# Mask and maximum of attention scores as two operations over a bank, fewer idle matmuls, and a new order on all engines

## The diff under test

The mask and the maximum become two VectorE operations over a whole bank, in both attentions. The masked maximum is now kept negated by the reduction, the exponential no longer has a scale of -1, and it waits for a new semaphore, `maxed`.

```diff
-def masked_lowest(nc, out, lowest, bank, masks, g, j):
-    kind = 2 if (g, j) == (0, 0) else j % 2
-    for u in range(QUAD):
-        ins = nc.vector.tensor_tensor_reduce(out[:, u, :], bank[:, u * P:(u + 1) * P], masks[:, kind, :], -1.0, -NEG,
-                                             ALU.add, ALU.min, lowest[:, u:u + 1])
-    return ins
+def add_mask(nc, out, bank, masks, g, j):
+    return nc.vector.tensor_tensor(out[:], bank[:].rearrange("p (u q) -> p u q", u=QUAD), window_mask(masks, g, j), ALU.add)
...
                 def exps(at, j, k):
-                    act.wait_ge(masked, at.after(8, 2 * j + k + 1))
+                    act.wait_ge(maxed, at.after(8, 2 * j + k + 1))
                     for u in range(QUAD):
                         last = nc.scalar.activation(E[j % 2][k][:, u, :], Sm[k][:, u, :], ACT.Exp,
-                                                    bias=negmax[:, k, u:u + 1], scale=-1.0,
+                                                    bias=negmax[:, k, u:u + 1],
                                                     accum_out=sums[:, j % 2, k, u:u + 1])
...
-                    masked_lowest(nc, Sm[k], negmax[:, k, :], scoreB[k], masks, at.g, j).then_inc(masked, 1)
+                    add_mask(nc, Sm[k], scoreB[k], masks, at.g, j).then_inc(masked, 1)
+
+                def lowest(at, j, k):
+                    dve.wait_ge(masked, at.after(8, 2 * j + k + 1))
+                    nc.vector.tensor_reduce(negmax[:, k, :], Sm[k][:], AX.X, ALU.max, negate=True).then_inc(maxed, 1)
```

```diff
                 fill(At(0), "x", 0)
-                idle(At(0))
...
-                idle(At(1))
...
-                idle(At(2))
...
-                keep_busy(nc, spare, ident, 8)
...
-                idle(LAST)
...
-                keep_busy(nc, spare, ident, 8)
                 keep_busy(nc, spare, ident, 14)
                 mix(LAST, 3, 1)
                 project(LAST, 3, 0)
                 project(LAST, 3, 1)
-                keep_busy(nc, spare, ident, 14)
+                idle(LAST)
...
-                keep_busy(nc, spare, ident, 6)
-                keep_busy(nc, spare, ident, 8)
                 keep_busy(nc, spare, ident, 8)
...
-                keep_busy(nc, spare, ident, 8)
...
-                keep_busy(nc, spare, ident, 8)
-                keep_busy(nc, spare, ident, 8)
-                keep_busy(nc, spare, ident, 8)
-                keep_busy(nc, spare, ident, 8)
```

The lists of calls of TensorE, VectorE, ScalarE and GpSimd stand in a new order in both attentions and in the last layer. On VectorE, other calls often stand between an add (`maximum` or `mask_scores`) and its `lowest`, as here near the start of the first attention:

```diff
                 maximum(At(0), 0, 0, first=True)
                 maximum(At(0), 0, 1, first=True)
+                lowest(At(0), 0, 0)
                 fill(At(0), "v", 1)
+                lowest(At(0), 0, 1)
                 fill(At(0), "v", 2)
                 inverse(At(0), 0, 0)
-                inverse(At(0), 0, 1)
+                low(7)
                 fill(At(0), "v", 3)
                 fill(At(1), "x", 0)
                 low(8)
                 maximum(At(0), 1, 0)
+                lowest(At(0), 1, 0)
+                inverse(At(0), 0, 1)
                 maximum(At(0), 1, 1)
+                lowest(At(0), 1, 1)
```

More of the change, by code:

```diff
@@ L561, in _ @@
                 probs_out(At(1), 0, 1)
+                fill(At(2), "x", 0)
+                ffn.step_sizes(act, 0, 0)
                 exps(At(1), 1, 1)
                 fill(At(2), "q", 0)
+                exps(At(1), 2, 0)
+                fill(At(2), "q", 1)
+                fill(At(2), "q", 2)
+                phases.sines(act)
                 attention_high(At(1), 0, 0)
                 attention_high(At(1), 0, 1)
-                fill(At(2), "q", 1)
+                fill(At(2), "q", 3)
@@ L718, in _ @@
                 low(1)
+                others.vector(dve)
                 low(2)
@@ L739, in _ @@
                 maximum(At(0), 1, 0)
+                lowest(At(0), 1, 0)
+                inverse(At(0), 0, 1)
                 maximum(At(0), 1, 1)
+                lowest(At(0), 1, 1)
                 phases.angles(dve)
+                inverse(At(0), 1, 0)
+                maximum(At(0), 2, 0)
+                lowest(At(0), 2, 0)
                 phases.turns_off(dve, 0)
-                inverse(At(0), 1, 0)
-                phases.turns_off(dve, 1)
+                maximum(At(0), 2, 1)
+                lowest(At(0), 2, 1)
                 fill(At(1), "k", 0)
-                maximum(At(0), 2, 0)
+                fill(At(1), "k", 1)
                 inverse(At(0), 1, 1)
-                maximum(At(0), 2, 1)
-                fill(At(1), "k", 1)
-                fill(At(1), "k", 2)
                 maximum(At(0), 3, 0)
@@ L762, in _ @@
                 inverse(At(0), 3, 0)
-                ffn.scales(dve, 0)
-                residual(At(0), 0)
-                maximum(At(1), 0, 0)
-                inverse(At(0), 3, 1)
-                maximum(At(1), 0, 1)
-                fill(At(1), "v", 1)
+                maximum(At(1), 0, 0)
+                lowest(At(1), 0, 0)
+                maximum(At(1), 0, 1)
+                inverse(At(0), 3, 1)
+                lowest(At(1), 0, 1)
+                residual(At(0), 0)
+                ffn.scales(dve, 0)
@@ L769, in _ @@
+                inverse(At(1), 0, 0)
+                phases.turns_off(dve, 2)
+                maximum(At(1), 1, 0)
                 attention_low(At(0), 2, 0)
                 attention_low(At(0), 2, 1)
-                inverse(At(1), 0, 0)
+                fill(At(1), "v", 0)
+                maximum(At(1), 1, 1)
+                attention_low(At(0), 3, 0)
+                fill(At(1), "v", 1)
                 inverse(At(1), 0, 1)
                 fill(At(1), "v", 2)
-                attention_low(At(0), 3, 0)
@@ L775, in _ @@
-                maximum(At(1), 1, 0)
+                lowest(At(1), 1, 0)
+                fill(At(1), "v", 3)
+                statistics(At(0), 0)
+                lowest(At(1), 1, 1)
+                maximum(At(1), 2, 0)
                 attention_low(At(0), 3, 1)
-                fill(At(1), "v", 3)
-                maximum(At(1), 1, 1)
                 fill(At(2), "x", 0)
+                ffn.rounds(dve, 0, 0)
+                lowest(At(1), 2, 0)
+                phases.within_half_turn(dve)
@@ L780, in _ @@
+                maximum(At(1), 2, 1)
                 residual(At(0), 1)
-                ffn.rounds(dve, 0, 0)
+                inverse(At(1), 1, 0)
+                ffn.scales(dve, 1)
+                inverse(At(1), 1, 1)
                 ffn.rounds(dve, 0, 1)
-                maximum(At(1), 2, 0)
-                inverse(At(1), 1, 0)
-                maximum(At(1), 2, 1)
-                inverse(At(1), 1, 1)
-                statistics(At(0), 0)
+                inverse(At(1), 2, 0)
+                attention_low(At(1), 0, 0)
@@ L821, in _ @@
-                attention_low(At(1), 3, 0)
-                attention_low(At(1), 3, 1)
-                fill(At(2), "v", 3)
-                fill(At(3), "x", 0)
-                ffn.rounds(dve, 0, 2)
-                ffn.rounds(dve, 0, 3)
-                inverse(At(2), 0, 1)
+                attention_low(At(1), 3, 0)
+                fill(At(3), "x", 0)
+                attention_low(At(1), 3, 1)
+                maximum(At(2), 2, 0)
+                lowest(At(2), 2, 0)
+                maximum(At(2), 2, 1)
@@ L828, in _ @@
+                normalise(At(1), 0)
+                ffn.rounds(dve, 1, 0)
+                ffn.rounds(dve, 1, 1)
+                residual(At(1), 1)
                 inverse(At(2), 1, 0)
+                statistics(At(1), 1)
                 ffn.scales(dve, 2)
-                maximum(At(2), 2, 0)
-                maximum(At(2), 2, 1)
-                residual(At(1), 1)
-                statistics(At(1), 1)
                 inverse(At(2), 1, 1)
                 maximum(At(2), 3, 0)
-                ffn.rounds(dve, 1, 0)
+                lowest(At(2), 2, 1)
@@ L837, in _ @@
+                lowest(At(2), 3, 0)
+                fill(At(3), "k", 0)
+                fill(At(3), "k", 1)
                 inverse(At(2), 2, 0)
+                maximum(At(2), 3, 1)
+                fill(At(3), "k", 2)
                 inverse(At(2), 2, 1)
                 attention_low(At(2), 0, 0)
-                fill(At(3), "k", 0)
                 attention_low(At(2), 0, 1)
-                fill(At(3), "k", 1)
-                maximum(At(2), 3, 1)
+                fill(At(3), "k", 3)
+                ffn.rounds(dve, 1, 2)
@@ L853, in _ @@
                 residual(At(2), 0)
+                inverse(At(2), 3, 1)
                 fill(At(3), "v", 0)
+                inverse(At(3), 0, 0)
+                maximum(At(3), 1, 0)
+                lowest(At(3), 1, 0)
+                attention_low(At(2), 2, 0)
+                maximum(At(3), 1, 1)
+                lowest(At(3), 1, 1)
                 fill(At(3), "v", 1)
-                inverse(At(2), 3, 1)
-                inverse(At(3), 0, 0)
+                phases.lows(dve)
+                attention_low(At(2), 2, 1)
@@ L858, in _ @@
                 inverse(At(3), 0, 1)
-                maximum(At(3), 1, 0)
```

(190 more changed lines are left out.)

817 lines of the change are left out of this document (402 added, 415 removed).

## The program it belongs to

```python
# both attentions: 16 heads, window W = 64, a query sees 2 * W = 128 keys
scores = einsum('bnqd,bnkd->bnqk', qb, kw)
scores = where(mask, scores, neg)
out = einsum('bnqk,bnkd->bnqd', softmax(scores, axis=-1), vw)

x = _layernorm(x + _L0_attn_ref(x, w_qkv, w_out))          # first attention
x = _layernorm(x + _L0_ffn_ref(x, theta, phi, ...))        # sqrt((x cos)^2 + (x sin)^2)
x = _layernorm(x + _L1_attn_ref(x, wq, wk, wv, ...))       # local window + latent attention, gated
x = _layernorm(x + _L1_ffn_ref(x, w_gate, w_up, w_down))   # values rounded to FP4 blocks
```

## Where the time went without the edit

| | before |
|---|---|
| time, median of 3 runs | 370.67 us (370.43 to 371.09) |
| profiled execution: its own time | 370.82 us |
| span of its slowest core (core 6) | 369.1 us |
| spans of all cores | 368.0 to 369.1 us |
| busy in the span: TensorE | 348.4 us (94%) |
| VectorE | 282.6 us (77%) |
| ScalarE | 250.0 us (68%) |
| GpSimd | 186.5 us (51%) |

### One profiled run, no edit

How to read it: one execution, slowest core, us unless ns; L and a number is a source line. 1 busy time by engine, 2 the same in 40 slices (tenths; PEclk the granted TensorE clock), 3 DMA queues, 4 the chain that set the end, 5 groups by cost and what they waited for, 6 DMA issues and landing times. The chain is left out here.

```text
span 369.1 us, 10847 instructions; the slowest of 8 cores (368.0 to 369.1 us)
## 1 busy us (share of the span) xinstructions
PE 348.4 (94%) x4056; PEld 303.3 (82%) x4056; DVE 282.6 (77%) x1067; ACT 250.0 (68%) x794; POOL 186.5 (51%) x230
## 2 busy tenths in 40 slices
PE   8899999999999999998999899999996898999993
PEld 6888987999799988887887787887885688899972
DVE  2498875866895588866376896698899987999883
ACT  3646747675768669783378999899889964244433
POOL 5002346032535433676554478775788733574724
PEclk9999999999999999999999999999999999999998
DMA  6965710300050153000002001020010000000002
GB/s 172 321 191 116 175 65 2 88 3 2 2 115 3 37 136 87 3 2 3 2 0 60 2 13 35 2 60 4 2 37 12 3 2 1 0 2 0 16 28 73
DMA packets 12628, 17.28 MB, mean 47 GB/s; under 512 B 1568, under 2 KB 9760, under 8 KB 12192
## 3 DMA queue, kind: packets, MB, share of 16 engines
q1 hardware_dynamic: 12576, 16.59, 17.3%
HBM read 10.03 MB, written 1.05 MB: 30 GB/s over the span
## 5 line engine op out<-in xcount | busy, mean ns | idle before, releaser
L391 POOL TENSOR_TENSOR a_probs<-a_probs,a_inv 128x512 f32<-128x512 f32 x32 | 35.4, 1116 | 84.2 <-DVE a_inv L669 84.2
L461 ACT ACTIVATE a_probs<-a_scores,a_negmax 128x128 f32<-128x128 f32 x128 | 49.8, 395 | 11.9 <-DVE a_negmax L202 11.9
L1806 ACT ACTIVATE c_probs<-c_scores,c_negmax 128x128 f32<-128x128 f32 x128 | 49.7, 394 | 0.4 <-DVE c_negmax L202 0.3
L1681 POOL TENSOR_TENSOR c_probs<-c_probs,c_inv 128x512 f32<-128x512 f32 x32 | 33.6, 1061 | 11.5 <-DVE c_inv L2003 11.5
L202 DVE CUSTOM_DVE_ANT_0 c_scores<-c_score,masks 128x128 f32<-128x128 f32 x128 | 28.9, 284 | 5.5 <-PE c_score L2465 3.5
L202 DVE CUSTOM_DVE_ANT_0 a_scores<-a_score,masks 128x128 f32<-128x128 f32 x128 | 28.9, 285 | 4.2 <-ACT a_probs L461 2.0
L487 ACT COPY a_probsT<-a_trans 128x512 f32<-128x512 f32 x32 | 18.4, 582 | 9.7 <-PE a_trans L975 7.9
L461 ACT ACTIVATION_READ_ACCUMULATOR a_probs<-a_scores,a_negmax 128x1 f32 x128 | 24.6, 192 | 0.0
L1806 ACT ACTIVATION_READ_ACCUMULATOR c_probs<-c_scores,c_negmax 128x1 f32 x128 | 24.6, 192 | 0.0
L2465 PE MATMUL c_score<-c_kT,c_q 64*64 64x128 f32 x512 | 17.7, 275 | 3.5 <-DVE c_negmax L202 3.5
L3093 PE MATMUL d_down<-d_w,d_hT 128*128 128x256 f32 x84 | 19.4, 381 | 0.9 <-DVE x L3359 0.9
(11 more groups left out here) (316 smaller groups left out, 1237.4 us busy)
## 6 DMA issues: line engine op xcount, KB each, us to landing
a_v_shifted<-a_v SPq DMA_DIRECT2D x6, 512.0 KB, 4.8
a_staged<-L_attn_w_qkv SPq DMA_DIRECT2D x5, 512.0 KB, 11.3
c_v_shifted<-c_v SPq DMA_DIRECT2D x12, 128.0 KB, 2.3
x<-L_attn_x SPq DMA_DIRECT2D x4, 256.0 KB, 9.5
a_staged_o<-L_attn_w_out SPq DMA_DIRECT2D x2, 512.0 KB, 14.0
out<-x SPq DMA_DIRECT2D x8, 128.0 KB, 1.7
d_rows<-L_ffn_w_down SPq DMA_DIRECT2D x1, 704.0 KB, 10.5
d_rows<-L_ffn_w_gate SPq DMA_DIRECT2D x1, 640.0 KB, 6.0
```

The lines of the kernel that those rows point to most:

```text
L391: nc.gpsimd.tensor_tensor(e[:], e[:], inv[:, j % 2, k, :].unsqueeze(2).to_broadcast([P, QUAD, 2 * W]), ALU.mult).then_inc(normed, 1)
L461: last = nc.scalar.activation(E[j % 2][k][:, u, :], Sm[k][:, u, :], ACT.Exp, bias=negmax[:, k, u:u + 1], scale=-1.0, accum_out=sums[:, j % ...
L1681: nc.gpsimd.tensor_tensor(e[:], e[:], inv[:, j, k, :].unsqueeze(2).to_broadcast([P, QUAD, 2 * W]), ALU.mult).then_inc(normed, 1)
L1806: last = nc.scalar.activation(E[j][k][:, u, :], Sm[k][:, u, :], ACT.Exp, bias=negmax[:, k, u:u + 1], scale=-1.0, accum_out=sums[:, j, k, u ...
```

## Measured

The edit saved 2.6% of the run time.

| | before | after |
|---|---|---|
| time | 370.71 us | 361.49 us, median of four (360.49, 360.89, 362.09 and 389.34) |
| ratio | | 0.974 (95% interval 0.971 to 0.977): faster by 2.6% |
| profiled execution: its own time, span of its slowest core | 370.82, 369.1 us | 360.49, 358.8 us |
| busy: TensorE | 348.4 us | 336.1 us |
| VectorE | 282.6 us | 298.2 us |

In some executions (here the one of 389.34 us) some cores show a lower granted clock and the kernel takes several per cent longer; all times from here on are medians of the others, and 360.9 us is the changed kernel's.

What follows compares the result with a forecast made beforehand. VectorE and TensorE were taken to share the limit, with ScalarE nearly as full in the second attention. Terms: 3 and 1 us off, 6 and 1 on, about 1 for waits, over 370.67: 374.5 us, range 367.5 to 383.

Steps and rivals of the forecast that it cites:

- 3 and 1 off, 1 on for the clock: Idle matmuls removed: 3 us gained in the first attention, 1 between the attentions, against some 1 if the granted clock falls.
- What bounds the kernel: First attention: TensorE without gaps, VectorE working 110 of 145 us; second: VectorE 86.8 and ScalarE 93 of 102 us.
- I count half, 6 us: Second attention: two operations add 11.5 us of VectorE work, filling 98 of 102 us; half lengthens the kernel, 6 us.
- the second attention stays as long as it is: Rival: maxima fall in VectorE's spare 15 us, idle matmuls' 4 us remain gained, 367 us; any faster outcome had chance 0.27.
- mostly filled waits: Between the attentions, 165 to 190 us: removed idle matmuls mostly filled waits for other engines, so only 1 us gained.
- 36 and 68: Idle matmuls counted as removed: 36 between 20 and 165 us, 3 us gained; 68 between 165 and 190 us, 1 us.
- The expected cost of the passage's clock, 1 us: Between the attentions, 165 to 190 us: some 1 us lost if the granted clock falls without the idle matmuls.
- About 1 more for waits of the new order: Whole kernel: the reordered calls would bring new waits, about 1 us slower.

## Looking back

### Why the prediction was wrong

The forecast was 374.5 us, slower; measured were 361.5 us (360.9 as the runs below are compared), 2.6% faster than before. The main cause is the new order of the calls. With everything else of the change in place, the old order takes 377.6 us and the new one 360.9. The prediction gave the order no gain, and priced both other parts as if the order stayed.

All combinations that ran, medians in us:

| order | operations | 188 idle matmuls | 60 idle matmuls |
|---|---|---|---|
| old | fused | 370.3 | 367.3 |
| old | two | 380.5 | 377.6 |
| new | fused | not run | 361.6 |
| new | two | 371.4 | 360.9 |

Two terms of the forecast's sum failed. For the two operations and the new order it had 7 us more (6 for the second attention, 1 for waits); with all idle matmuls in place these cost 1.1 us together (370.3 to 371.4). For the removal of the idle matmuls it had 3 us less (3 and 1 off, 1 on for the clock); behind the new order it gave 10.5 (371.4 to 360.9). The second miss is the larger, 7.5 of some 13 us.

**What bounds the kernel: right.** TensorE has no gap in the first attention and VectorE and ScalarE are nearly full in the second; both hold after the change too.

**The cost of the two operations: near in the old order, none to be measured in the new.** The prediction took 0.36 us more for a bank, 11.5 us of VectorE time in each attention, and let half of it, 6 us, lengthen the second attention. Put alone into the old order, the two operations cost 10.2 us, 7.9 of them in the second attention of the slowest core and 6.3 to 6.7 in that of the other seven: VectorE was full from 270 to 300 us, near the stage's end, the exponentials waited 6.0 us for maxima, and TensorE's granted clock fell to 0.50 from 288 to 294 us on the slowest core after TensorE had worked 1.2 of 4 us. The step "I count half, 6 us" failed for the new order: in the changed kernel the exponentials wait 1.7 us, the clock stays at 1.00, and putting the fused operations back changes 360.9 to 361.6 us, which is within the intervals. That this is so because the new lists put the maxima where VectorE has time to spare fits these numbers, but no run changed the places of the maxima alone. It is the rival that the prediction named ("the second attention stays as long as it is"); its time, 367 us, was too long because of the next point.

**The idle matmuls: the step that sized them was taken from one order.** The prediction counted 3 us for those in the first attention and nothing on balance for those in the passage, since they "mostly filled waits". In the old order that is what their removal gives, 2.9 us (370.3 to 367.3): when they go, TensorE waits in their place, 4.2 us of gaps in the first attention, and the second attention becomes 2.3 us longer. In the new order what TensorE needs is ready when it comes to it. From 20 us to the end of the first attention TensorE works 145.3 of 145.4 us, against 145.9 of 150.1 in the old order without the idle matmuls: nearly the same work, and 4.7 us less time. So each idle matmul then costs nearly its whole time: putting them back costs 10.5 us, by the trace 5.2 in the first attention and 5.8 in the passage. (By the lists of calls, of the 128 left out 52 went from the first attention up to its last projection, 60 from the passage and 16 from the start; the prediction's 36 and 68 are 8 too few in all. At 0.11 us each the 112 would be 12.3 us.) The expected cost of the passage's clock, 1 us, did not appear. TensorE worked 9.4 of 11.1 us there and the granted clock stayed at 1.00.

**"About 1 more for waits of the new order": the sign was wrong.** The new order took waits away. The change from 370.3 us adds up along one path: 2.9 us for the idle matmuls in the old order, 5.7 for the order with fused operations (367.3 to 361.6), and 0.7, not beyond the intervals, for the two operations. By stage, the first attention is 6.3 us shorter and the passage 5.3; the second attention gave back 1.7. With the new form in the first attention alone, and the idle matmuls out everywhere, two executions took 361.3 and 362.6 us, so most of what the order gives beyond the idle matmuls (367.3 to 360.9 us) lies in the first attention.

The Trainium skill, page "TensorE: Matmul & The Clock Gate", section "Part 2: What happens when you issue a matmul", says that matmuls stay in program order and only weight loads are pulled ahead. The traces agree as far as they show it: in the old order without idle matmuls, one bank that had not been read out yet (1.6 us until `a_att_l` was written) held the whole queue. The same page of the Trainium skill, section "Part 1: The HAM clock gate", says that TensorE is throttled by default and that activity releases it. The run with the two operations alone agrees, with 0.50 after a stretch in which TensorE worked 1.2 of 4 us; but most of the idle matmuls of this kernel were not needed for it in the new order, with 1.00 in the passage and in the first attention without them.

Open: which engine's list brings the gain within the first attention; what the new order gives with fused operations while all idle matmuls stay; whether other places for the maxima in the old lists would do as well; how the lengthening of the old order's second attention divides exactly between the clock and VectorE; and why that second attention is about 2 us longer once the idle matmuls ahead of it are gone (113.0 to 115.3 us with fused operations), when in the new order it takes 114.4 to 114.7 us with them and without. No run took these apart.

### What to carry to other kernels

A filler, or a longer operation, on a nearly full engine has no price of its own: the same 128 idle matmuls cost 2.9 us in one order and 10.5 in another (fused operations in the first, two operations in the second), and the same two operations 10.2 us in one and nothing measurable in the other. When a change reorders every engine's list, ask how many of the bound engine's busy microseconds are real work: here about 5 us of idle matmuls in a first attention without gaps and about 6 in the passage, which only an order without waits could cash in. Spare time on an engine that gets more work is a place where the work may fit: here the old order lost 6 to 8 us there and the new one nothing that can be measured.

### What the runs showed of the hardware that was not expected

TensorE's granted clock stayed at 1.00 on all cores from 20 us on through the passage with 128 idle matmuls fewer, in the new order and in the old order with fused operations, though TensorE was busy only 9.3 of 12.9 us in the old order's passage. It fell later, in the second attention of the old order with two operations, to 0.50 from 288 to 294 us on the slowest core; and with two operations in the old order and the idle matmuls out, three of the eight cores lost it already at the end of the first attention (0.72 from 168 to 174 us).

The fall is not the same on cores that run the same program. In the profiled execution of the kernel before, seven cores kept 1.00 through the second attention and one did not. Busy time from 278 us on, core 6 and core 7 (columns as above, TensorE first, the clock third from the end):

```profile
278.00:282.00 4.00, 2.26 (x54) 1.91 (x54) 3.98 (x24) 4.00 (x18) 4.00 (x6) 1.00 0.01 2
282.00:286.00 4.00, 2.76 (x70) 2.10 (x59) 3.47 (x24) 4.00 (x21) 3.06 (x6) 1.00 0.02 6
```

```profile
278.00:282.00 4.00, 2.25 (x38) 1.97 (x34) 3.85 (x21) 4.00 (x17) 4.00 (x5) 0.87 0.00 0
282.00:286.00 4.00, 3.67 (x63) 2.66 (x59) 3.16 (x24) 3.62 (x18) 2.61 (x6) 0.71 0.02 6
```

In the first four of these microseconds TensorE is busy for nearly the same time on both (2.26 and 2.25 us), and only core 7 loses the clock, for the most part in the next four. Its second attention took 113.5 us, those of the others 113.0. With the new order and fused operations, five cores lost the clock for a while and took 116.1 to 116.4 us for that stage, three kept it and took 114.9. So equal busy time did not mean equal clock here, and the fall went with 0.5 and with 1.2 to 1.5 us more on the core that had it.
